# Moving the residual add of a filtered-convolution kernel from GpSimd to VectorE

## The edit

The add of a weighed tile to its residual tile moves from GpSimd's program to VectorE's, behind the eight weighing instructions of a unit. GpSimd waits for it and asks for the store, as before.

```diff
         @block_ctx.gpsimd
         def _(pool):
             for t in range(TOTAL):
-                pool.wait_ge(y_set, 4 * (t + 1))
-                pool.wait_ge(gam_add, GI * (t // 8 + 1))
-                v = res[:, t % RS, :, :]
-                nc.gpsimd.tensor_tensor(v, v, zs[:, t % ZS, :, :], ALU.add).then_inc(r_add, 1)
                 pool.wait_ge(r_add, t + 1)
                 n = ROWS * (t % TILES)
-                pool.dma_start(out[t // TILES, :, n:n + ROWS, :], v).then_inc(stored[t % RS], 16)
+                pool.dma_start(out[t // TILES, :, n:n + ROWS, :], res[:, t % RS, :, :]).then_inc(stored[t % RS], 16)
...
                         v = zs[:, (2 * u + e) % ZS, j, :]
                         stt(v, v, wt[:, b % 2, n:n + 1], ps[:, 2 + j, C * e:C * (e + 1)],
                             ALU.mult, ALU.add).then_inc(y_set, 1)
+                for t in (2 * u, 2 * u + 1):
+                    dve.wait_ge(y_set, 4 * (t + 1))
+                    dve.wait_ge(gam_add, GI * (t // 8 + 1))
+                    v = res[:, t % RS, :, :]
+                    tt(v, v, zs[:, t % ZS, :, :], ALU.add).then_inc(r_add, 1)
```

## What the kernel has to compute

```python
xf = jnp.fft.fftshift(jnp.fft.fft2(x, norm='ortho'), axes=(-2, -1))
mag = jnp.abs(xf).mean(axis=1)
center = mag[:, h0:h0 + M, w0:w0 + M].reshape(B, M * M)
hid = jax.nn.relu(center @ w1 + b1)
params = hid @ w2 + b2
kern = _aniso_kernels(params)          # 7 x 7 for each image
stacked = jnp.concatenate([xf.real, xf.imag], axis=1)
filt = jax.vmap(conv_one)(stacked, kern)
real_f, imag_f = (filt[:, :C], filt[:, C:])
rr = jnp.einsum('bchw,oc->bohw', real_f, wr)
ii = jnp.einsum('bchw,oc->bohw', imag_f, wr)
out_f = jnp.fft.ifftshift(jax.lax.complex(rr, ii), axes=(-2, -1))
return jnp.fft.ifft2(out_f, norm='ortho').real + x
```

## Where the time went without the edit

| | |
|---|---|
| time, median of 3 runs (lowest to highest) | 1785.2 us (1778.14 to 1807.19) |
| profiled execution: its time, its span | 1773.64 us, 1771.8 us |
| TensorE matmul busy | 1686.6 us (95%) |
| VectorE busy | 1014.8 us (57%) |
| GpSimd busy | 750.0 us (42%) |
| ScalarE busy | 596.0 us (34%) |
| moved by DMA | 541.51 MB, mean 306 GB/s |
| chain that ended last | PE 86%, DMA 3%, POOL 2%, DVE 2%, ACT 2% |

### One profiled run, no edit

The page is one execution under the profiler, slowest core; times in us unless marked ns, Lnnn a source line. Parts: engine busy times, 40 slices in busy tenths (PEclk is TensorE's granted clock), DMA queues, the critical chain, the costliest instruction groups (busy, mean ns, idle before and its releaser), DMA issues.

```text
span 1771.8 us, 35892 instructions
## 1 busy us (share of the span) xinstructions
PE 1686.6 (95%) x14658; PEld 1221.3 (69%) x14658; DVE 1014.8 (57%) x2205; ACT 596.0 (34%) x1017; POOL 750.0 (42%) x516
## 2 busy tenths in 40 slices
PE   4778999999999999999999999999999999999995
PEld 1346777776776777677777777777677777777774
DVE  0044775557744677446864477545774568755552
ACT  1333333333333333333334333333333333232221
POOL 0002435444443444443443544444444444555555
PEclk8878999999999999999999999999999999999998
DMA  9982999888997889978999889989899777788863
GB/s 368 395 333 94 335 328 343 323 317 319 339 330 269 322 322 329 355 259 316 327 327 349 312 300 331 338 320 325 316 334 347 281 239 267 277 277 316 291 236 119
DMA packets 149580, 541.51 MB, mean 306 GB/s; under 512 B 17394, under 2 KB 17657, under 8 KB 149418
## 3 DMA queue, kind: packets, MB, share of 16 engines
q1 hardware_dynamic: 112554, 404.99, 65.1%
q0 software_dynamic: 36864, 134.23, 19.2%
HBM read 404.94 MB, written 134.22 MB: 304 GB/s over the span
## 4 chain that ended last, share of the span: by engine, by line
PE 86%; DMA 3%; POOL 2%; SPq 2%; DVE 2%; ACT 2%; issue 1%; DVEq 0%; POOLq 0%
PE ps L465 49%; PE ps L494 8%; PE ps L515 7%; PE ps L482 7%; PE ps L425 5%; PE ps L564 2%; POOL res L403 2%; DMA xn<-in_xn 2%; PE ps L452 1%; SPq L351 1%; PE ps L620 1%; DVE zs L968 1%; PE ps L629 1%; SPq L377 1%; PE ps L556 1%
## 5 line engine op out<-in xcount | busy, mean ns | idle before, releaser
L403 POOL TENSOR_TENSOR res<-res,zs 128x1024 f32<-128x1024 f32 x256 | 603.4, 2357 | 932.9 <-DVE zs L968 930.2
L465 PE MATMUL ps<-wrt_sb,xc 128*128 128x256 f32 x4096 | 979.9, 388 | 0.0
L465 PEld LDWEIGHTS ps<-wrt_sb,xc 128*128 128x128 f32 x4096 | 761.0, 192 | 171.3 <-issue 64.9
L981 DVE TENSOR_TENSOR res<-res,ps 128x512 f32<-128x512 f32 x512 | 317.5, 682 | 410.7 <-PE ps L515 356.2
L667 ACT ACTIVATE zs<-ps 128x512 f32<-128x512 f32 x512 | 305.5, 597 | 696.8 <-PE ps L465 692.2
L968 DVE SCALAR_TENSOR_TENSOR zs<-zs,wt,ps 128x256 f32<-128x256 f32 x1024 | 412.3, 475 | 213.7 <-PE ps L494 213.5
L406 POOL DMA_DIRECT2D out<-res x256 | 146.4, 572 | 80.8 <-POOL res L403 71.6
L494 PE MATMUL ps<-dsb,expand_sb 8*128 8x256 f32 x2048 | 147.5, 402 | 14.2 <-issue 12.7
L515 PEld LDWEIGHTS ps<-comb_sb,turned 32*128 32x128 f32 x4096 | 126.3, 186 | 45.1 <-issue 45.1
L515 PE MATMUL ps<-comb_sb,turned 32*128 32x128 f32 x4096 | 150.8, 283 | 2.7 <-DVE res L981 2.7
L667 ACT ACTIVATE dsb<-ps 128x512 f32<-128x512 f32 x144 | 86.0, 597 | 169.6 <-PE ps L482 103.3
(11 more groups left out here) (123 smaller groups left out, 672.0 us busy)
## 6 DMA issues: line engine op xcount, KB each, us to landing
xc<-in_xc SPq DMA_DIRECT2D x256, 512.0 KB, 5.3
res<-in_xm SPq DMA_DIRECT2D x256, 512.0 KB, 4.8
out<-res POOLq DMA_DIRECT2D x256, 512.0 KB, 5.2
xn<-in_xn SPq DMA_DIRECT2D x224, 512.0 KB, 7.1
res<-in_xn SPq DMA_DIRECT2D x32, 512.0 KB, 13.7
fold_sb<-in_fold SPq DMA_DIRECT2D x1, 448.0 KB
spread_m_sb<-in_spread_m SPq DMA_DIRECT2D x1, 448.0 KB
comb_sb<-in_comb SPq DMA_DIRECT2D x1, 256.0 KB
```

Of the source, the lines that this page charges most:

```text
L403: nc.gpsimd.tensor_tensor(v, v, zs[:, t % ZS, :, :], ALU.add).then_inc(r_add, 1)
L465: last = mm(ps[:, pair, C * i:C * (i + 1)], xc[:, t % XS, h, P * n:P * (n + 1)], wrt_sb[:, h, :], start=(h == 0), stop=(h == CH - 1))
L981: tt(rows, rows, ps[:, 2 + i, :].rearrange("p (n o) -> p n o", o=OG), ALU.add).then_inc(gam_add, 1)
```

## A guess before measuring

TensorE, 95% busy, was taken to bound the kernel. To 1785 us came some 20 us for late units, less 5 us for faster weighing and 2 us at the end: about 1798 us, 8 in 10 between 1768 and 1828 us.

## On the chip

Slower: a run takes 2.2% more time than it did.

The changed kernel took 1830.01 us (median of 4 runs, 1823.63 to 1832.15). The kernel before took 1788.35 us in the same comparison; the ratio is 1.022, with a 95% interval of 1.0181 to 1.0258. By the ratio the change costs about 39 us, and all four runs take longer than the longest of before. That it is slower is clear; whether by more than 2% is not, as the interval holds 1.02.

What follows compares the result with a forecast made beforehand.

Steps and rivals of the forecast that it cites:

- That TensorE bounds the kernel: Whole kernel: TensorE is 95% busy, fed unit by unit; GpSimd's adds lie beside that chain except at the very end.
- The price of an add: On VectorE, two adds per unit at 1.22 us each, with the wait on the last weighing 2.75 us per unit.
- The further 0.3 us per unit: Ahead of the moved adds in each unit: VectorE waits about 0.3 us for the last weighing.
- the step that failed: Before the next spread: only 0.3 us follow the gamma adds, so what makes them late stops TensorE.
- an ordinary unit: The unit shown: 2.04 us idle + 0.5 us given back against 2.75 us; late by 0.2 us, within the slack.
- units where VectorE has much to do: Units with the direction work, the exponents or the table scaling: late by an estimated 1 to 3 us each.
- three or four heavy units: In each of seven batches, three or four units late by 1 to 3 us each: some 20 us in all.
- a faster weighing: Weighing on VectorE without GpSimd's adds: gives back 5 us, taken off the some 20 us.
- Its other give-back: Chain's scalar_tensor_tensor on VectorE: 715 ns over the run, 482 ns without GpSimd's adds; two per unit give back 0.5 us.
- The end: At the kernel's end: two adds of 2.36 us on GpSimd become two of 1.22 us on VectorE, -2 us.

## Afterwards

### Why the prediction had the direction, and missed the cause and most of the size

In a unit VectorE weighs two tiles, does a few small steps of the chain that makes the filter of the next image, and makes four gamma adds, for which it needs a result of TensorE, the gamma spread. The next unit opens with another matmul group of TensorE, the spread.

**The main cause.** The change made the kernel slower, 1830.01 against 1788.35 us (ratio 1.022, 1.0181 to 1.0258), because in four of the sixteen units of an image (a unit is two output tiles, numbered from 0) the two adds, 2.35 us together, stand behind the weighing and ahead of steps of the filter chain on VectorE that other engines wait for. In units 1, 2 and 5 the step reads the one PSUM bank that the whole chain shares (the hidden layer, the parameters, the scale tables), and TensorE, which takes its matmuls in order, waits for that bank. In unit 3 the step is the half angle, which ScalarE waits for ahead of copies that TensorE needs. With the adds kept on VectorE but moved behind these steps in just these four units, the kernel took 1776.48 us against 1778.49 for the kernel before (ratio 1.0004, 0.997 to 1.0037), and of TensorE's new waits none was left.

**That TensorE bounds the kernel, and that only what makes it wait costs.** This held. With VectorE adding in the other twelve units and GpSimd in these four, VectorE was busy 1188.1 us instead of 1014.8 and the time stayed (ratio 0.9988, 0.995 to 1.0025). With VectorE adding in these four alone the time was 1823.12 us (ratio 1.0261, 1.0216 to 1.0305): the loss goes with the place of the adds and not with their number.

**The price of an add.** The prediction priced an add at 1.22 us, from a tensor_tensor of 1029 elements in the part of the trace where GpSimd was idle; the adds took 1218 ns. The further 0.3 us per unit for waiting on the last weighing did not appear: the group of adds has 0.0 us of idle time ahead of it.
The Trainium skill, on the page "VectorE: DVE Perf Modes", section "Why `tensor_tensor` can't do 2×_2P or 4×", says that a tensor_tensor needs the second read port for its second tensor and so can't read one tensor through both. The 1218 ns for 1024 elements, hardly under the 1224 ns for 1029, agree with one rate for both; no run here tests the port itself.

**What makes TensorE wait: the step that failed.** The prediction said that the adds would make VectorE's four gamma adds late, with only 0.3 us from their end to the next spread. The gamma adds were not late: over seven images the median idle time of VectorE ahead of them is at least 0.49 us in each of the sixteen units, and 4.64 us in the unit where the hidden layer is read. TensorE had stopped earlier in the unit, so the gamma spread came later too: with the adds behind the read VectorE idled 3.09 us there, 1.55 us less, which is what the unit loses. The prediction looked at the wait that ended last in an ordinary unit, and the units that lose have another one. It also looked for units where VectorE has much to do (the direction, the exponents, the table scaling). The unit of the hidden layer, which it did not name, holds only two small steps, 0.47 us together, and loses 1.55 us. TensorE's matmuls waited 12.0 us for the read of the parameters, 11.3 us for that of the scale tables, 9.0 us for that of the hidden layer, and 7.1 us for ScalarE's copies (2.1 before); the first and third were not there before, and the second came to 0.6 us.

**The size.** The prediction expected three or four heavy units in each of seven images, 1 to 3 us each, and put some 20 us into the sum. The number of units and the loss of each came out near that (units 1, 2, 3 and 5 lose 1.55, 1.91, 0.91 and 2.11 us), but these are 6.5 us per image or 45 us in seven. The 20 us were less than half of that, and less than the prediction's own terms give: 3.5 units of 2 us in seven images are 49 us, and its lower end, three units of 1 us, is 21 us. That the loss of each unit fits is in part luck, as the units lose it by another wait. The predicted 1798 us is 32 us under the measured 1830.01, which lies 2 us above the upper end of the range; the measured ratio on the 1785.2 us that the prediction started from would be 1824 us.

**What GpSimd's absence gives back.** The prediction took off 5 us for a faster weighing. No run shows this term: the weighing took 476 ns after and 475 before, so it is zero. Its other give-back, 0.5 us a unit from the chain's scalar_tensor_tensor, took a mean for every instruction. The mean did fall, from 715 to 480 ns, but before the change 108 of the 136 took 475 to 486 ns as well, and the other 28 took 1.23 to 2.77 us.

What got faster were instructions with operands in SBUF only, where GpSimd was adding beside them. A tiny add of one column, in the direction step, has a mean of 2508 ns before the change, but that mixes one of 160 ns, ahead of GpSimd's first add, with seven of 2834 to 2850 ns; after the change all eight take 160 ns. The copy of the hidden layer took 796 to 807 ns in seven cases before and 274 ns in the first; after, 275 ns. From the groups of VectorE by line (busy, mean ns of one | idle before), in the kernel after:

```profile
L850 DVE TENSOR_TENSOR pc<-pc 128x1 f32<-128x1 f32 x8 | 1.3, 160 | 0.3
L840 DVE TENSOR_SCALAR hid_rep<-ones,hid 32x128 f32<-32x128 f32 x8 | 2.2, 275 | 0.3
```

and in the kernel before:

```profile
L844 DVE TENSOR_SCALAR hid_rep<-ones,hid 32x128 f32<-32x128 f32 x8 | 5.9, 736 | 0.3
```

One of the seven tiny adds, from the timeline of the kernel before:

```profile
1237.52 2.85 DVE L854 TENSOR_TENSOR pc<-pc 128x1 f32<-128x1 f32 x1
```

GpSimd's add beside it runs from 1237.97 to 1240.34, and the tiny add ends at 1240.37. So the direction step, which the prediction called heavy for its 2508 ns, got lighter in each image by more than the two adds cost (2.7 us from this instruction alone, against 2.35 us), and its unit lost 1.91 us all the same, because the read of the parameters, which frees the bank, stands at the start of the step. The weighing has one operand in PSUM.
The Trainium skill, on the page "SBUF — State Buffer", section "SBUF: two separate sides", says that VectorE and GpSimd share a pair of SBUF ports which one instruction holds to its end, VectorE when it has two SBUF inputs or runs in a two-port mode. The traces agree in that the tiny add, with two inputs in SBUF, ends 0.03 us behind an add of GpSimd in all seven images, and that the weighing, with one input in SBUF and one in PSUM, does not change. By the records the tiny add began 0.45 us ahead of that add; why it was held even so is not shown.

**The end.** The prediction gave back 2 us there. From the start of the last spread to the end of the span it was 17.2 us before (1771.8 - 1754.6) and 15.7 us after (1830.3 - 1814.65), 1.5 us less.

**What stays open.** In the pair of traces units 6, 10, 12 and 13 lose another 15 us. These units vary in both kernels. In one image unit 12 took 13.95 us before and 16.92 after, with 12.71 us of busy TensorE and the full granted clock (2.4 GHz) in both, and unit 13 after took 16.28 us with a mean granted clock of 0.79, so in part at the lower level of 1.2 GHz. The adds in these units are not what costs: two kernels that kept them there, one with the adds moved behind the reads in units 1, 2, 3 and 5, the other with GpSimd adding in those four, lost 4.3 and 2.0 us in units 6, 10, 12 and 13 by their traces, and took the time of the kernel before. What makes these units vary was not tested. It is not needed for the cause: the ratio of the times allows a loss of 32 to 46 us, and the four units lose 45 us.

### What to carry to other kernels

A share of idle time on an engine does not say that work can be put anywhere on it: before moving work to an engine, list the small instructions behind the place whose results another engine waits for in order, above all reads that free a shared PSUM bank. Put the moved work behind them, in the gap where the engine idles; here that took back the whole loss of 2%, and gained nothing over the kernel before. Compare two traces unit by unit where a kernel is periodic: the units that lose name the instruction.

### What the runs showed of the hardware that was not expected

GpSimd's adds of 2357 ns hold back a one-column VectorE add to 2834 to 2850 ns (160 ns without them), while weighing with a PSUM operand is not held back at all (475 and 476 ns). In some images TensorE's granted clock dipped from 2.4 to 1.2 GHz in the unit of the scale tables, which has a run of matmuls 7 and 128 columns wide ahead of the mixing, in both kernels. Windows of that unit of one image (busy time of PE, PEld, DVE, ACT and POOL, then the mean granted clock as a share of 2.4 GHz, DMA share, GB/s), in the kernel after:

```profile
885.95:890.00 4.05, 4.05 (x16) 3.08 (x16) 0.85 (x2) 0.54 (x1) 0.00 (x0) 0.58 0.99 350
```

and in the kernel before:

```profile
853.14:861.00 7.86, 7.86 (x48) 6.30 (x48) 7.45 (x18) 1.28 (x3) 4.59 (x3) 0.78 0.93 308
```

Both means hold time at either level. After, the stretch at 0.58 follows a wait of 2.17 us; before, there was a dip without a wait (TensorE is busy in all 7.86 us). So a dip in this unit is not the mark of the change, and the waits are the better evidence.
